# First chunk's gates in the third layer's banks, chunk 1's centred copies on VectorE, filler matmuls on TensorE, and x loaded in four groups

### What is the reference?

```
x = x + binconv_bn_clip(layernorm_over_channels(x))     # 3x3 convolution of signs, batch norm, clip to [-1, 1]
t = tokens(x)                                            # x: 32 x 64 x 56 x 56 f32
feat = mean over the batch of layernorm(t)
w = softmax(feat @ Wr + br)                              # 8 experts, one gate per token and expert
h = relu(bn(layernorm(t) @ W1[e] + b1[e]))
h = relu(bn(h @ W2[e] + b2[e]))
out = t + sum over e of w[e] * (h @ Wo[e] + bo[e])
```

### What was edited?

It does five things. The fold of the experts' constants (c2sel) runs right after the convolution, in bank 2. TensorE gets `keep_warm` steps, four matmuls of 224 columns each whose results nobody reads, at nine points between the convolution and chunk 0. Chunk 0's gate matmuls use banks 6 and 7, and its first layer 2 half runs before the gates are ready. Chunk 1's centred values are copied out of PSUM by VectorE, not ScalarE. And x is loaded in four groups of eight images with a semaphore each, placed between the other transfers.

```diff
+                def load_group(q, s, g):
+                    images = slice(BG * g, BG * g + BG)
...
                 def chunk(k, s, first, left):
+                    if left > 1:
+                        sp.wait_ge(x1g_done, G * k + 1)
+                        load_group(k + 2, s, 0)
+                    if not first:
+                        store(k - 1, G - 1)
                     if left > 1:
                         sp.wait_ge(x1g_done, G * k + 2)
-                        load_half(k + 2, s, 0)
-                    if not first:
-                        store(k - 1, G - 1)
+                        load_group(k + 2, s, 1)
                     if left:
                         spread_rs(k + 1, 1 - s)
+                    store(k, 0)
                     if left > 1:
+                        sp.wait_ge(x1g_done, G * k + 3)
+                        load_group(k + 2, s, 2)
                         sp.wait_ge(x1g_done, G * k + G)
-                        load_half(k + 2, s, 1)
-                    for g in range(G - 2):
-                        store(k, g)
+                        sp.wait_ge(u_done[1], k + 3)
+                        load_group(k + 2, s, 3)
+                    store(k, 1)
                     if left:
                         spread_gates(k + 1, 1 - s)
                     store(k, G - 2)
...
+                pe.wait_ge(f_pool, FOLD_ALL)
+                for a in range(2):
+                    for n in range(PAIRS):
+                        last = mm(ps[0:2 * E, L2_BANKS[0], C * a:C * a + C], c2sel[:, n, a, :], wo[:, n, :], start=(n == 0), stop=(n == PAIRS - 1))
+                last.then_inc(c2_full, 1)
+
+                def keep_warm(steps):
+
+                    for _ in range(steps):
+                        for low, high in TILES:
+                            rows_ = slice(64 * low, 64 * low + 64)
+                            mm(ps[64 * high:64 * high + 64, ACC_BANKS + low, 0:NG // 2], centre64[rows_, :], w1[rows_, 0:NG // 2], start=True, stop=True)
+
+                pe.wait_ge(a_kept, GA * TWOS + 2)
+                keep_warm(4)
                 pe.wait_ge(a_stats, TWOS + 1)
                 mm(ps[:, 0, 0:1], halves[:], MEANS, start=True, stop=True).then_inc(s_pe, 1)
+                keep_warm(2)
...
+                keep_warm(10)
                 for p in range(STEPS):
                     first_centre(p)
+                keep_warm(2)
                 prep(AHEAD, 0, 0, AHEAD.var)
+                keep_warm(9)
                 first_deviations()
-                pe.wait_ge(f_pool, FOLD_ALL)
...
-                for i in range(2):
-                    layer1(0, 0, 0, i)
+                keep_warm(3)
+                layer1(0, 0, 0, 0)
+                keep_warm(2)
+                layer1(0, 0, 0, 1)
+                keep_warm(1)
                 prep(AHEAD, 0, 0, AHEAD.logits)
+                layer2(0, 0, 0, True, RP - 1)
                 prep(STEADY, 1, 1, STEADY.centre[0])
                 prep(AHEAD, 0, 0, AHEAD.turn)
-                pe.wait_ge(f_dve, 1)
                 prep(AHEAD, 0, 0, AHEAD.wb)
                 prep(STEADY, 1, 1, STEADY.centre[1])
...
# TensorE, wb of AHEAD: placed_done is waited for, then to_half's matmuls, and only then wT_done
-                        pe.wait_ge(wT_done, q + 1)
+                        bank = ACC_BANKS
...
+                        pe.wait_ge(wT_done, q + 1)
...
# ScalarE
                 prep(AHEAD, 0, 0, AHEAD.gate)
-                prep(STEADY, 1, 1, STEADY.centre[0])
-                prep(STEADY, 1, 1, STEADY.power[0])
                 prep(AHEAD, 0, 0, AHEAD.turn)
                 prep(AHEAD, 0, 0, AHEAD.wb)
-                prep(STEADY, 1, 1, STEADY.centre[1])
-                prep(STEADY, 1, 1, STEADY.power[1])
+                prep(STEADY, 1, 1, STEADY.power[0])
...
+                            if first and u == 0 and i == 1:
+                                prep(STEADY, 1, 1, STEADY.power[1])
...
# VectorE: keep_centred(0) ahead of the chunks, keep_centred(1) after chunk 0's first layer2_out
+                def keep_centred(p):
+
+                    dve.wait_ge(centre_done, STEPS + p + 1)
+                    bank = L2_BANKS[1]
+                    V.tensor_copy(xc[:, 1, p], ps[:, bank:bank + 2, 0:NG]).then_inc(xc_kept, 1)
...
+                dve.wait_ge(c2_full, 1)
+                V.tensor_tensor(expert_const[0:2 * E, :], expert_const[0:2 * E, :], ps[0:2 * E, L2_BANKS[0], 0:P], ALU.add).then_inc(c2_done, 1)
```

More of the change, by code:

```diff
@@ L143, in metaformer_kernel @@
         f_act = sem("f_act")
-        f_dve = sem("f_dve")
         s_act = sem("s_act")
@@ L157, in metaformer_kernel @@
         s_bn = sem("s_bn")
-        x_loaded = [sem(f"x_loaded{p}") for p in range(STEPS)]
+        x_loaded = [sem(f"x_loaded{g}") for g in range(G)]
         t_done = sem("t_done")
@@ L174, in metaformer_kernel @@
         first_spread = sem("first_spread")
+        c2_full = sem("c2_full")
+        c2_done = sem("c2_done")
         rb_loaded = [sem(f"rb_loaded{p}") for p in range(STEPS)]
@@ L275, in _ @@
                     load_images(m)
-                def load_half(q, s, p):
-                    images = slice(2 * BG * p, 2 * BG * p + 2 * BG)
+                def load_group(q, s, g):
+                    images = slice(BG * g, BG * g + BG)
                     for h in range(2):
-                        sp.dma_start(xin[64 * h:64 * h + 64, s, images], x[images, :, RP * h + q, :].rearrange("b c w -> c b w")).then_inc(x_loaded[p], 16)
+                        sp.dma_start(xin[64 * h:64 * h + 64, s, images], x[images, :, RP * h + q, :].rearrange("b c w -> c b w")).then_inc(x_loaded[g], 16)
                 sp.wait_ge(a_stats, 1)
                 for q in range(2):
-                    for p in range(STEPS):
+                    for g in range(G):
                         if q:
-                            sp.wait_ge(x_loaded[p], 32)
-                        load_half(q, q, p)
+                            sp.wait_ge(x_loaded[g], 32)
+                        load_group(q, q, g)
                 def spread_rs(q, s):
@@ L318, in chunk @@
                     if left > 1:
-                        sp.wait_ge(x1g_done, G * k + 2)
-                        load_half(k + 2, s, 0)
+                        sp.wait_ge(x1g_done, G * k + 1)
+                        load_group(k + 2, s, 0)
                     if not first:
                         store(k - 1, G - 1)
+                    if left > 1:
+                        sp.wait_ge(x1g_done, G * k + 2)
+                        load_group(k + 2, s, 1)
                     if left:
                         spread_rs(k + 1, 1 - s)
+                    store(k, 0)
                     if left > 1:
+                        sp.wait_ge(x1g_done, G * k + 3)
+                        load_group(k + 2, s, 2)
                         sp.wait_ge(x1g_done, G * k + G)
-                        load_half(k + 2, s, 1)
-                    for g in range(G - 2):
-                        store(k, g)
+                        sp.wait_ge(u_done[1], k + 3)
+                        load_group(k + 2, s, 3)
+                    store(k, 1)
                     if left:
@@ L585, in layer2 @@
                     pe.wait_ge(v_done[ab], unit + 1)
-                    if ab == 0 and u == 0:
+                    if ab == 0 and u == 0 and k:
                         pe.wait_ge(g_done, k + 1)
@@ L593, in layer2 @@
                         pe.wait_ge(wT_done, k + 2)
+                    if ab == 1 and k == 0 and u == 0:
+                        pe.wait_ge(xc_kept, 2 * STEPS)
                     if ab == 1 and left > 1 and u in (5, 7):
@@ L608, in layer3 @@
                             pe.wait_ge(v_done[ab], unit + 2)
+                        if k == 0 and u == 0:
+                            pe.wait_ge(g_done, 1)
                         if Q == 0:
@@ L638, in prep @@
                         pe.wait_ge(xc_done, STEPS * q + STEPS)
+                        if at is AHEAD:
+                            pe.wait_ge(c2_done, 1)
                         if at is STEADY:
@@ L645, in prep @@
                         pe.wait_ge(feat_done, q + 2)
-                        bank = Y
+                        bank = ACC_BANKS
                         if at is STEADY:
@@ L657, in prep @@
                         pe.wait_ge(gate_done, q + 1)
+                        bank = ACC_BANKS
                         if at is STEADY:
                             pe.wait_ge(v_done[0], UNITS * (q - 1) + UNITS - 2 + 2)
+                            bank = Y
                         pe.sem_inc(turn_free, 1)
-                        mm(ps[0:C, Y, 0:W], gate_w[:], ident[0:C, 0:W], start=True, stop=True).then_inc(wT_full, 1)
+                        mm(ps[0:C, bank, 0:W], gate_w[:], ident[0:C, 0:W], start=True, stop=True).then_inc(wT_full, 1)
                     if h == at.wb:
-                        pe.wait_ge(wT_done, q + 1)
+                        bank = ACC_BANKS
```

(34 more changed lines are left out.)

### What does the profiler show before the change?

How to read it: one execution, slowest core, us unless ns; L and a number is a source line. 1 busy time by engine, 2 the same in 40 slices (tenths; PEclk the granted TensorE clock), 3 DMA queues, 4 the chain that set the end, 5 groups by cost and what they waited for, 6 DMA issues and landing times. The chain is left out here.

```text
span 1347.8 us, 36336 instructions
## 1 busy us (share of the span) xinstructions
PE 1287.7 (96%) x14692; PEld 672.2 (50%) x14692; DVE 817.4 (61%) x1468; ACT 881.1 (65%) x1122; POOL 652.3 (48%) x580
## 2 busy tenths in 40 slices
PE   5999769999999999999999999999999999999997
PEld 3788525544445445444444544544445555534453
DVE  4444646666656566566665566665665656666654
ACT  5677656666666667666766666676666666666653
POOL 0142414554555544555644555445556455555453
PEclk9999979999999999999999999999999999999999
DMA  9897403343334442333442434423333334344221
GB/s 210 192 197 198 80 14 70 77 84 70 64 70 77 83 91 52 75 77 77 84 86 47 83 65 83 91 58 70 76 77 84 74 59 82 72 81 87 45 48 28
DMA packets 260976, 112.50 MB, mean 83 GB/s; under 512 B 241544, under 2 KB 245216, under 8 KB 260832
## 3 DMA queue, kind: packets, MB, share of 16 engines
q1 hardware_dynamic: 259568, 108.86, 39.5%
q0 software_dynamic: 1264, 1.61, 0.6%
HBM read 84.25 MB, written 26.17 MB: 82 GB/s over the span
## 5 line engine op out<-in xcount | busy, mean ns | idle before, releaser
L993 DVE SCALAR_TENSOR_TENSOR v<-ps,negb,wb 128x448 f32<-128x448 f32 x896 | 573.0, 678 | 413.2 <-PE ps L599 405.1
L801 ACT ACTIVATE h<-ps,bias 128x896 f32<-128x896 f32 x448 | 450.3, 1005 | 280.7 <-PE ps L575 278.0
L614 PE MATMUL ps<-v,wo 64*64 64x448 f32 x3584 | 472.7, 540 | 10.4 <-issue 9.7
L599 PE MATMUL ps<-h,w 64*64 64x448 f32 x3584 | 470.2, 540 | 4.2 <-issue 3.5
L575 PE MATMUL ps<-xc,w 64*64 64x448 f32 x3584 | 468.1, 540 | 6.4 <-issue 6.0
L474 POOL TENSOR_TENSOR sums<-sums 128x448 f32<-128x448 f32 x112 | 127.7, 1140 | 339.7 <-ACT sums L807 339.7
L599 PEld LDWEIGHTS ps<-h,w 64*64 64x64 f32 x3584 | 180.7, 133 | 178.9 <-issue 153.7
L614 PEld LDWEIGHTS ps<-v,wo 64*64 64x64 f32 x3584 | 173.7, 133 | 168.8 <-issue 148.1
L575 PEld LDWEIGHTS ps<-xc,w 64*64 64x64 f32 x3584 | 163.0, 132 | 183.9 <-issue 171.4
L468 POOL TENSOR_TENSOR o<-xin,gconst 128x448 f32<-128x448 f32 x112 | 125.1, 1137 | 206.4 <-DMA out<-o 95.0
L478 POOL TENSOR_TENSOR o<-o,sums 128x448 f32<-128x448 f32 x112 | 127.5, 1139 | 8.8
(11 more groups left out here) (163 smaller groups left out, 626.5 us busy)
## 6 DMA issues: line engine op xcount, KB each, us to landing
xa<-in_x SPq DMA_DIRECT2D x128, 196.0 KB, 5.2
xin<-in_x SPq DMA_DIRECT2D x112, 224.0 KB, 5.0
out<-o SPq DMA_DIRECT2D x224, 112.0 KB, 2.5
spread<-rs_rows SPq DMA_DIRECT2D x108, 224.0 KB, 4.2
wb<-gate_rows SPq DMA_DIRECT2D x54, 112.0 KB, 2.8
rs_rows<-rs SPq DMA_DIRECT2D x54, 7.0 KB
gate_rows<-wT SPq DMA_DIRECT2D x54, 1.8 KB
rows<-in_L_ffn_g POOLq DMA_DIRECT2D x2, 256.0 KB, 5.2
```

The costliest lines, as they stand in the source:

```text
L599: last = mm(ps[64 * i:64 * i + 64, L2_BANKS[ab] + low, 0:NG], w2[rows_, Q + QUADS * i, :], h[rows_, u % 2, i, ab, :], start=True, stop=True)
L614: last = mm(ps[64 * par:64 * par + 64, ACC_BANKS + low, 0:NG], wo[rows_, 2 * Q + d, :], v[rows_, u % 2, par ^ (g % 2), d, :], start=(Q == ...
L801: A(h[:, u % 2, i], ps[:, L1_BANKS:L1_BANKS + 2, 0:NG], ACT.Relu, bias=bias[:, 0, q:q + 1]).then_inc(h_done[i], 1)
L993: last = V.scalar_tensor_tensor(out=v[:, u % 2, ab, d, :].rearrange("p (b w) -> p b w", w=W), in0=ps[:, L2_BANKS[ab] + d, 0:NG].rearrange( ...
```

### What were the times without the change?

| what | value |
|---|---|
| time, median of three runs | 1347.0 us (1344.51 to 1348.73) |
| the profiled execution's own time | 1349.55 us |
| its span | 1347.8 us |
| mean granted TensorE clock | 0.989 |
| busy: PE, ScalarE, VectorE, GpSimd | 1287.7, 881.1, 817.4, 652.3 us |
| PE idle ahead of layer 3, ended by "issue" (L614) | 9.7 us |
| PE idle ahead of layer 1, ended by "issue" (L575) | 6.0 us in all, 4.3 us after 200 us |
| PE idle ahead of layer 2, ended by "issue" (L599) | 3.5 us |
| layer 1, 2, 3 matmuls (64x64, 448 columns) | 540 ns each, modelled, overlapping |

### What was predicted before the run?

The prediction took a serial chain over three engines to bound the kernel up to the first v, then TensorE. Its sum was 1347 - 6 (opening) - 4 (steady part) = 1337 us, between 1330 and 1343.

### What happened to the run time?

Run time went down by 1.0%.

| what | before | after |
|---|---|---|
| median of six runs | 1345.76 us (1342.81 to 1348.73) | 1331.97 us (1329.2 to 1334.23) |
| ratio, 95% interval | | 0.9896 [0.9878, 0.9914] |
| profiled execution's own time, span | 1349.55, 1347.8 us | 1330.27, 1328.4 us |
| mean granted TensorE clock | 0.989 | 0.998 |
| PE idle ended by "issue", 200 to 1340 us | 18.3 us | 12.1 us |

The kernel is 13.8 us faster. The spans of the two traces differ by more, 19.4 us, because the trace of before is one of its longer executions and the trace of after one of its shorter. The table load that ends the convolution stage, which the change leaves alone, comes at 160.27 us before and at 157.72 after, and anywhere from 156.30 to 160.04 in the traces of the six experiments.

What follows compares the result with a forecast made beforehand.

Steps and rivals of the forecast that it cites:

- Fillers keep the clock.: Opening chain: fillers hold TensorE's clock, worth about 1.3 us at the deviations, 0.8 at the first centring, 0.8 at the gates.
- The feared slow fillers: Slower case, chance 0.03: ten filler steps take 0.75 us each, not 0.38, ending 3.5 us after first centring could begin.
- the 0.3 us of fillers in the way of the batch norm's sums: Opening chain: fillers ahead of the batch norm's sums were counted as a cost of 0.3 us.
- The gates no longer wait for wT: Opening chain, gates: they no longer wait for wT, which ScalarE copies behind chunk 1's squares, a gain of 0.9 us.
- Layer 2 runs before the gates are ready: Opening chain, before the first v: layer 2 runs earlier, so v need not wait for it, a gain of 3.7 us.
- VectorE's copy of chunk 1's centred values holds things back: Opening chain: VectorE's copy of chunk 1's second half delays layer 2's second half and the variance, costing some 1.5 us.
- the 5.7 of the terms: Opening chain: its forecast gains less its forecast costs, which the prediction gave as a net gain of about 6 us.
- 4 us, uncertain, from 0 to 10: Steady part: quarters of x kept away from the spread thin out TensorE's stops inside matmul groups, gaining 4 us.
- the sum supposed: Whole kernel: the opening's 6 us and the steady part's 4 us were both subtracted from 1347, giving 1337 us.

### Why was the prediction right, and which of its terms were not?

The forecast was 1337 us, 10 us under before; measured were 1331.97 us, 13.8 under before, 2 us inside the fast end of the stated range. Both sources of gain were named: a shorter opening, which is the serial chain from the last convolution to the first output of layer 2 (6 us), and fewer stops of TensorE in the steady part, where chunk follows chunk (4 us). Their sizes were not right: in the two traces, which differ by more than the medians do, they are 5.1 and 10.5 us.

The main cause is the place of x's transfers among the others. With the new loads of x put alone into the kernel before it took 1337.75 us against 1349.52, 9.8 us less. With everything changed but the four groups of x issued in pairs at the old places, the kernel lost about 9.5 us of the 13.8 again. And holding back only the second half of x in the kernel before gave 0.93% of the 1.04% that the whole change gives. The place works through TensorE's instruction stream: a refill of instructions that falls into a pile of spread, x and stores comes late, and TensorE stops inside a group of matmuls until 1.2 to 1.7 us after the refill's packet has landed. The rest is the opening. Beside the new loads it is worth 0.31%, 4.2 us, by two ratios whose intervals overlap; with the fillers taken out of the changed kernel it was 6.9 us slower, so the fillers carry that part.

- **"Fillers keep the clock."** Right in the traced execution. It was granted 1.00 from 160 to 200 us, where the mean had been 0.74. The matmuls that spread 1/std took 1.73 us instead of 3.27 (forecast 1.3 us of gain), those that spread the gates 0.97 instead of 1.76 (0.8), and from the table load that ends the convolution stage to the variance 0.9 us were won (0.8, at the first centring). The feared slow fillers did not come: the ten steps ahead of the first centring took 4.0 us and ended before it could begin. Nor did the 0.3 us of fillers in the way of the batch norm's sums: the first of those matmuls runs 1.92 us after the table load in both kernels.
- **"The gates no longer wait for wT", 0.9 us.** Right. The gates' matmuls follow their input `placed` by 0.05 us instead of 0.91.
- **"Layer 2 runs before the gates are ready", 3.7 us.** Right for the first v, layer 2's output times the gates: it follows the copy of the gates to wb by 0.04 us instead of 3.70. But not all of it is gain. Two groups of matmuls, 1.5 us, which had filled that gap now stand behind v.
- **"VectorE's copy of chunk 1's centred values holds things back", 1.5 us.** This term was mis-sized, and the copy itself held back little. Between the first v and layer 2 of unit 1 there were 4.3 us before and 8.1 us after, a cost of 3.8 us. The two groups, one 0.77 us behind the other, are 1.5 us of it. The copy was done at 187.87 us, but ScalarE's square of the copied values, placed behind two outputs of layer 1, started only at 190.44 and held TensorE up by 1.2 us. The wait until ScalarE had emptied a bank of layer 1 was 1.18 us in this stretch instead of 0.52. Up to that point the opening wins 4.1 us, not the 5.7 of the terms. One stop of 1.0 us fewer in chunk 0, which was not forecast, brought it to 5.1.
- **"4 us, uncertain, from 0 to 10" in the steady part.** This is the term that was mis-sized most. The trace gives 10.5 us, measured by the times of ScalarE's outputs of layer 1, and the new loads alone 9.8 us of the whole time. It had been set against 17.5 us of TensorE's idle time ended by "issue". Such rows start at the modelled end of a matmul and leave out what follows a stop: that idle time fell by only 6.2 us, while 10.5 us went. Before, behind one stop of 1.96 us the clock was at half for about three microseconds more. In the changed kernel the stop in the same unit of that chunk was 0.52 us by the same rows, and the clock stayed; that the stop brings the fall is not shown, as others as long were followed by none.
- **The opening and the loads do not add up as the sum supposed.** With all of the change but the new loads, the kernel was no faster than before (1348.3 against 1349.52 us, ratio 1.0 [0.9985, 1.0015]). In its trace the chain up to layer 1's first output was 2.65 us shorter, but the clock fell once more at 186 us, one stop came in chunk 0, and the chunks behind lost 2.1 us more. The fillers and the layer 2 moved ahead shift where the refills fall in a chunk, and that may be the reason for the stops. It was not tried by itself, and why the clock fell there and not in the changed kernel, with the same instructions on TensorE, is open.

### What carries over to other kernels?

In a long unrolled kernel the instructions of TensorE arrive by the same DMA engines as the data. Where a trace shows TensorE halting inside a group with "issue" as the reason and the DMA share near 1, look for transfers that need not go out at that time and hold them behind the ones that must. In the kernel before, holding back the second half of x by one wait and two moved lines gave 0.9% (1338.78 against 1351.91 us), as much as quarters of x in new places. When a chain is reordered, check every engine's own order for the next link too: the copy had gone to VectorE, but the square behind it stood in ScalarE's old queue, and TensorE idled 1.2 us for it. And see what ran in a gap before counting the gap as gain, as those matmuls still have to run.

### What did the runs show of the hardware that was not expected?

- The pauses of TensorE end 1.2 to 1.7 us after a 16 KB packet of the instruction queue has landed, in all 25 pauses of over 1.4 us in the traces of before and after. TensorE's weight loads were held up for 2.4 us where the data queue had 83% of the DMA engines, and for 1.0 us where it had 52%.
- The convolution stage ended between 156.30 and 160.27 us in the eight traces, so spans of single executions differ by up to 4 us before the part under study begins.
- Fillers do not guarantee the clock. With the same instructions on TensorE it stayed at 1.00 from 184 to 192 us in the trace of the changed kernel and fell to 0.50 at 188 to 190 us in both traces with x back in its old places, in halves and in quarters. The other five executions of the changed kernel had mean clocks of 0.995 to 0.998, and the two slowest had 0.995 and 0.996.
